# Attention sums on ScalarE, residual add and low part of v on GpSimd

### What does this kernel compute?

```python
x = x + 0.5 * ffn(layernorm(x))
x = x + attn(layernorm(x))
x = x + 0.5 * ffn(layernorm(x))

def attn(x):                                   # 16 heads (H) of 8 (E)
    q, k, v = (x @ q_w.T), (x @ k_w.T), (x @ v_w.T)      # (B, T, H, E)
    lc  = sigmoid(tanh(x @ cs_w1.T + cs_b1) @ cs_w2.T + cs_b2)
    lam = clip(sigmoid(decay) * (1 + 0.2 * lc[..., None]), 0, 0.9995)
    # over time, per head:
    state = state * lam[..., None] + k[..., None] * v[None, :]
    out   = einsum('bhe,bhef->bhf', q, state)
    return out @ o_w.T

def ffn(x):                                    # 128 -> 512 -> 128
    return gelu(x @ binarize(w1).T + b1) @ binarize(w2).T + b2
```

### What was edited?

In attention, ScalarE takes the sum and the sum of squares of each tile of 128 tokens with the accumulator of its activation, in place of VectorE's statistics. The result of a block, turned back, is copied from PSUM by ScalarE (`keep_tokens`) and added to the residual by GpSimd (`add_attn`), in place of VectorE's add. The low part of v is a subtraction on GpSimd (`split_v_lo`) from a kept copy of v, in place of the second projection. c1 is written in four groups of 32 output partitions, each a quarter of the tokens, and c2 reads it with four weights that are zero outside their group. `sum_heads` and `out_proj` are issued in halves, and the uses of `turn` and the work of ScalarE are put into other steps.

```diff
-    ATTN_ORDER = ["in", "c1", "v", "c2", "v_lo", "k", "q", "out"]
+    ATTN_ORDER = ["in", "v", "c1", "c2", "k", "q", "out"]
...
 # GpSimd
+            def add_attn(n):
+                pool.wait_ge(turn_drained, turn_attn(n, "out", n == NB - 1) + 1)
+                rows = slice((n - 1) % NB * TILES, ((n - 1) % NB + 1) * TILES)
+                nc.gpsimd.tensor_tensor(x_res[:, rows, :], x_res[:, rows, :], y_tok[:], ALU.add
+                                        ).then_inc(x_added, 1)
+
+            def split_v_lo(m):
+                pool.wait_ge(v_hi_done, m + 1)
+                if m > 0:
+                    pool.wait_ge(v_moved, 64 * m)
+                nc.gpsimd.tensor_tensor(v_stage[:, 1, :], v_sb[:], v_stage[:, 0, :].bitcast(F32), ALU.subtract
+                                        ).then_inc(v_lo_done, 1)
...
                 for f in range(E):
-                    if f == 4:
+                    if f == 3:
                         inverse_std(NB + n + 2, par)
-                    if f == 6 and not last:
+                    if f == 2 and not last:
+                        split_v_lo(n + 1)
+                    if f == 4 and not last:
                         clip_decay(n + 1, 1 - par)
+                    if f == 7:
+                        add_attn(n)
                     s = n * E + f
                     pool.wait_ge(scan_done, s + 1)
...
 # ScalarE
                 elif what == "v":
                     if n is not None:
+                        act.wait_ge(v_lo_done, n + 1)
                         act.wait_ge(v_moved, 64 * (n + 1))
-                    nc.scalar.copy(v_stage[:, 0, :], turn[:]).then_inc(turn_drained, 1)
-                elif what == "v_lo":
-                    nc.scalar.copy(v_stage[:, 1, :], turn[:]).then_inc(turn_drained, 1)
+                    nc.scalar.copy(v_sb[:], turn[:]).then_inc(turn_drained, 1)
+                    act.wait_ge(turn_drained, use + 1)
+                    nc.scalar.copy(v_stage[:, 0, :], v_sb[:]).then_inc(v_hi_done, 1)
...
+            def sums(n, par):
...
+                for t in range(TILES):
+                    nc.scalar.activation(xn[:, par, t, :], x_res[:, ahead * TILES + t, :], ACT.Identity,
+                                         accum_out=x_sum[:, par, t:t + 1]).then_inc(x_sum_done, 1)
+
+            def square_sums(n, par):
...
+                nc.scalar.mul(neg_mean[:, par, :], x_sum[:, par, :], -1.0 / D).then_inc(neg_mean_done, 1)
+                act.wait_ge(neg_mean_done, n + 1)
+                for t in range(TILES):
+                    ins = nc.scalar.activation(xn[:, par, t, :], x_res[:, ahead * TILES + t, :], ACT.Square,
+                                               bias=neg_mean[:, par, t:t + 1],
+                                               accum_out=square_sum[:, par, t:t + 1])
+                ins.then_inc(square_sum_done, 1)
+
+            def keep_tokens(n, last):
...
+                nc.scalar.copy(y_tok[:].rearrange("p t d -> p (t d)"), turn[:]).then_inc(turn_drained, 1)
...
                             keep_xT(use)
-                    if not last:
-                        for at, what in ((1, "c1"), (2, "v"), (3, "c2"), (4, "v_lo"), (5, "k"), (6, "q")):
-                            if f == at:
-                                project(what, turn_attn(n, what), 1 - par, n)
-                    if f == 2 and not first:
+                        sums(n, par)
+                    if f == 6 and not first:
+                        result_attn(1 - par, n)
+                    if not last and 1 <= f <= 5:
+                        project(ATTN_ORDER[f], turn_attn(n, ATTN_ORDER[f]), 1 - par, n)
+                    if f == 2:
+                        square_sums(n, par)
+                    if f == 4 and not first:
                         keep_heads(n)
-                    if f == 3 and not first:
-                        result_attn(1 - par, n)
-                    if f == 6:
+                    if f == 5:
                         normalise(1, n, par, TILES)
+                    if f == 7:
+                        keep_tokens(n, last)
...
 # VectorE
-                    if f < 2:
-                        next_norm(1, n, par, lambda g, m, p: tile_stats(g, m, p, f * TILES // 2, TILES // 2))
-                    elif f == 2:
-                        next_norm(1, n, par, lambda g, m, p: moments(g, p, range(TILES)))
...
-                    if f == 6:
-                        add_result(turn_attn(n, "out", last), NB - 1 if first else n - 1)
             blocks(dve, attn)
+            dve.wait_ge(x_added, NB)
             blocks(dve, ffn(1))
...
 # TensorE
-                if what == "v_lo":
+                if what == "c1":
+                    for i in range(REP):
+                        ins = nc.tensor.matmul(turn[i * DH:(i + 1) * DH, 0:CHUNK], cs_w1T[:],
+                                               xT[:, i * CHUNK:(i + 1) * CHUNK], start=True, stop=True)
+                elif what == "c2":
+                    for i in range(REP):
+                        ins = nc.tensor.matmul(turn[:, i * CHUNK:(i + 1) * CHUNK], cs_w2T[:, i, :], c1[:],
+                                               start=True, stop=True)
+                else:
+                    w = {"q": projT[:, 0, :], "k": projT[:, 1, :], "v": v_wT[:]}[what]
                     for half in HALVES:
-                        nc.tensor.matmul(turn[:, half], v_wT[:], xT[:, half], start=True, stop=False)
-                        ins = nc.tensor.matmul(turn[:, half], neg_ident[:], v_stage[:, 0, half], start=False,
-                                               stop=True)
...
                     if f == 0:
                         turn_in(turn_attn(n, "in", last), NB + n + 1, 1 - par, shared=first)
-                    if not last and 1 <= f <= 6:
-                        what = ATTN_ORDER[f]
-                        project(what, turn_attn(n, what))
+                    if f == 6 and not first:
+                        out_proj(n - 1, 1)
+                    if not last and 1 <= f <= 5:
+                        project(ATTN_ORDER[f], turn_attn(n, ATTN_ORDER[f]))
+                    if f == 0 and not first:
+                        sum_heads(n - 1, 0, 1)
                     if f == 2 and not first:
-                        sum_heads(n - 1, 1)
-                    if f == 3 and not first:
-                        out_proj(n - 1)
-                    if f == 6:
-                        sum_heads(n, 0)
+                        sum_heads(n - 1, 1, 0)
+                    if f == 4 and not first:
+                        sum_heads(n - 1, 1, 1)
+                    if f == 5 and not first:
+                        out_proj(n - 1, 0)
                     if f == 7:
                         turn_out(turn_attn(n, "out", last), NB + n - 1, 1 - par)
+                        sum_heads(n, 0, 0)
+                    if f == 7 and last:
+                        sum_heads(n, 0, 1)
```

More of the change, by code:

```diff
@@ L22, in macaron @@
     HID = w1.shape[0]
+    REP = P // DH
     TOKENS = SEQS * T
@@ L27, in macaron @@
     NJ = HID // P
+    CHUNK = BLK // REP
     assert D == P and HEADS * E == P and BLK % T == 0 and NB % 2 == 0 and NB >= 4 and NJ % 2 == 0 and E % 4 == 0
@@ L44, in macaron @@
     TURN_ATTN = 2 * NB + 1
-    ATTN_ORDER = ["in", "c1", "v", "c2", "v_lo", "k", "q", "out"]
-    TURN_FFN2 = TURN_ATTN + 6 + len(ATTN_ORDER) * (NB - 1) + 2
+    ATTN_ORDER = ["in", "v", "c1", "c2", "k", "q", "out"]
+    TURN_FFN2 = TURN_ATTN + 5 + len(ATTN_ORDER) * (NB - 1) + 2
     def turn_ffn(phase, n, what):
         if isinstance(n, int) and n == NB - 1 and what == "out":
-            return (TURN_ATTN + 1, TURN_FFN2 + 2 * n)[phase]
+            return (TURN_ATTN, TURN_FFN2 + 2 * n)[phase]
         return (1, TURN_FFN2)[phase] + 2 * n + {"in": 0, "out": 1}[what]
@@ L57, in turn_first @@
     def turn_first(what):
-        return TURN_ATTN + {"v": -1, "v_lo": 0, "c1": 2, "c2": 3, "k": 4, "q": 5}[what]
+        return TURN_ATTN + {"v": -1, "c1": 1, "c2": 2, "k": 3, "q": 4}[what]
     def turn_attn(n, what, last=False):
         order = ["in", "out"] if last else ATTN_ORDER
-        return TURN_ATTN + 6 + len(ATTN_ORDER) * n + order.index(what)
+        return TURN_ATTN + 5 + len(ATTN_ORDER) * n + order.index(what)
     with ExitStack() as ctx:
@@ L82, in macaron @@
         rstd = sb("rstd", [P, 2, TILES])
+        x_sum = sb("x_sum", [P, 2, TILES])
+        neg_mean = sb("neg_mean", [P, 2, TILES])
+        square_sum = sb("square_sum", [P, 2, TILES])
+        y_tok = sb("y_tok", [P, TILES, D])
         minus_half = sb("minus_half", [P, TILES])
@@ L93, in macaron @@
         c2 = sb("c2", [P, BLK])
-        c1 = sb("c1", [DH, BLK])[:]
+        c1 = sb("c1", [P, CHUNK])
         state = sb("state", [P, NP, BLK])
@@ L100, in macaron @@
         v_stage = sb("v_stage", [P, 2, BLK], F32R)
+        v_sb = sb("v_sb", [P, BLK])
         ident = sb("ident", [P, P])
@@ L117, in macaron @@
         projT = sb("projT", [P, 4, P])
```

(141 more changed lines are left out.)

### Where does the old version spend its time?

One profiled execution on the slowest core, in us unless ns is written; L12 is line 12 of the kernel. 1 busy time (PEld: TensorE's weight loads), 2 busy tenths in 40 slices (PEclk: granted clock), 3 DMA queues, 4 the chain that ended last, 5 costly groups with the idle time before them and its releaser, 6 DMA issues.

```text
span 454.9 us, 4783 instructions
## 1 busy us (share of the span) xinstructions
PE 384.0 (84%) x1535; PEld 212.6 (47%) x1535; DVE 408.2 (90%) x729; ACT 267.4 (59%) x341; POOL 242.7 (53%) x183
## 2 busy tenths in 40 slices
PE   0899999988886987986987879869844689999996
PEld 0667777753333233332332332333311247777774
DVE  5999999950898999999999999999999989999863
ACT  2699999975335244453542543535501459999983
POOL 3254333341377587686695785866956863333300
PEclk9999999999969798898998998989978789999999
DMA  9700000021030120110110301101100000112213
GB/s 240 202 1 1 1 1 0 1 58 34 1 71 25 30 62 1 46 46 0 48 46 1 92 2 46 46 2 47 46 2 0 0 0 1 47 46 78 62 48 92
DMA packets 21168, 17.90 MB, mean 39 GB/s; under 512 B 1524, under 2 KB 18968, under 8 KB 21144
## 3 DMA queue, kind: packets, MB, share of 16 engines
q1 hardware_dynamic: 19216, 16.78, 13.9%
q10 hardware_dynamic: 1928, 0.82, 0.7%
HBM read 5.02 MB, written 4.19 MB: 20 GB/s over the span
## 4 chain that ended last, share of the span: by engine, by line
PE 48%; DVE 44%; ACT 5%; issue 1%; DMA 1%; POOL 1%; DVEq 0%; ACTq 0%; POOLq 0%
DVE state L645 23%; DVE work L633 11%; PE turn L784 8%; PE turn L666 6%; PE work L711 6%; PE work L712 6%; PE acc L730 5%; PE acc L726 4%; PE acc L727 4%; DVE bn L536 3%; DVE x_res L570 3%; PE acc L807 2%; PE work L794 2%; PE turn L776 2%; PE acc L815 1%; DVE gelu_lo L590 1%
## 5 line engine op out<-in xcount | busy, mean ns | idle before, releaser
L283 POOL TENSOR_TENSOR qS<-qT,state 128x1024 f32<-128x1024 f32 x64 | 151.1, 2365 | 74.2 <-DVE state L645 74.2
L645 DVE TENSOR_TENSOR_SCAN state<-lam,work 128x1024 f32<-128x1024 f32 x64 | 145.8, 2278 | 4.4 <-DVE work L633 0.5
L633 DVE TENSOR_TENSOR work<-work,kT 128x1024 f32<-128x1024 f32 x64 | 77.4, 1210 | 12.3 <-PE work L794 12.3
L403 ACT ACTIVATE state<-work,b_sb,alpha 128x1024 f32<-128x1024 f32 x64 | 77.3, 1208 | 14.8 <-PE work L712 14.2
L242 POOL TENSOR_SCALAR var_eps<-mean_var 128x8 f32<-128x8 f32 x24 | 25.0, 1042 | 86.2 <-DVE mean_var L546 85.4
L590 DVE TENSOR_TENSOR gelu_lo<-state,gelu_hi 128x1024 fp32r<-128x1024 f32 x48 | 58.3, 1216 | 9.0 <-ACT gelu_hi L414 8.9
L711 PE MATMUL work<-xT_hi,sign1T 128*128 128x512 f32 x128 | 59.9, 468 | 5.6 <-DVE state L645 4.1
L712 PE MATMUL work<-xT_lo,sign1T 128*128 128x512 f32 x128 | 51.7, 404 | 0.0
L794 PE MATMUL work<-xT_hi,pick_v 128*128 128x512 f32 x64 | 26.6, 501 | 24.6 <-DVE state L645 24.4
L389 ACT ACTIVATE xn<-x_res,neg_mean_rstd,rstd 128x128 f32<-128x128 f32 x92 | 37.8, 488 | 8.9 <-POOL neg_mean_rstd L251 8.9
L536 DVE BATCH_NORM_STATS2 bn<-x_res 128x6 f32<-128x128 f32 x192 | 40.0, 278 | 2.8 <-DMA x_res<-in_L_attn_x 2.8
(11 more groups left out here) (94 smaller groups left out, 598.8 us busy)
## 6 DMA issues: line engine op xcount, KB each, us to landing
x_res<-in_L_attn_x SPq DMA_DIRECT2D x8, 512.0 KB, 4.6
xT_hi<-v_stage SPq DMA_DIRECT2D x16, 256.0 KB, 3.1
xT_lo<-v_stage SPq DMA_DIRECT2D x16, 256.0 KB, 3.7
out<-x_res SPq DMA_DIRECT2D x7, 512.0 KB, 3.2
qS<-in_L_ffn_w ACTq DMA_DIRECT2D x2, 256.0 KB
out<-x_res SPq DMA_DIRECT2D x2, 256.0 KB, 2.3
state<-in_L_attn_q_w ACTq DMA_DIRECT2D x1, 64.0 KB, 5.4
state<-in_L_attn_k_w ACTq DMA_DIRECT2D x1, 64.0 KB, 4.9
```

Of the source, the lines that this page charges most:

```text
L283: nc.gpsimd.tensor_tensor(qS[:, f, :], qT[:, par, :], state[:, f % NP, :], ALU.mult).then_inc(qS_done, 1)
L403: nc.scalar.activation(gelu[:, j, :], work[:, j % 2, :], ACT.Gelu, bias=b1_sb[:, j:j + 1], scale=alpha1[:, j:j + 1]).then_inc(work_drained, 1)
L633: nc.vector.tensor_tensor(work[:, f % 2, :], work[:, f % 2, :], kT[:, par, :], ALU.mult).then_inc(kv_done, 1)
L645: nc.vector.tensor_tensor_scan(state[:, f % NP, :], lam[:, par, :], work[:, f % 2, :], 0.0, ALU.mult, ALU.add).then_inc(scan_done, 1)
```

### How fast was the old version?

| | |
|---|---|
| time before | 456.82 us |
| profiled execution, own time | 456.72 us |
| its span | 454.9 us |
| TensorE busy | 384.0 us (84%) |
| VectorE busy | 408.2 us (90%) |
| ScalarE busy | 267.4 us (59%) |
| GpSimd busy | 242.7 us (53%) |
| mean granted TensorE clock | 0.939 of full |
| chain that ended last | PE 48%, DVE 44%, ACT 5% |

### What was predicted before the run?

The prediction took VectorE to bound attention, busy 30.18 us of a 31.06 us block. From 456.8 us it took 20 for eight blocks and 3 at the entry, and added 3 at the exit: about 437 us, range 431 to 447.

### What happened to the run time?

Change in run time: -6.1%.

The changed kernel takes 428.26 us (median of 4 runs, 428.16 to 428.55) against 456.23 us before (4 runs, 455.24 to 457.25): a ratio of 0.9388, 95% interval 0.9363 to 0.9412, or 28.0 us less. The forecast was 437 us.

The account below looks back on a forecast made before the run.

Parts of the forecast that it names:

- Eight blocks, "some 20 us": Attention blocks: with statistics and residual add off VectorE, a block falls from 31.06 to about 28.2 us, saving some 20 us.
- GpSimd and ScalarE keep up: Attention blocks: GpSimd's work rises to about 26.9 us a block, ScalarE's to 22 to 23, both below 28.2.
- TensorE's slots get room: Attention blocks: without the second projection of v and most of c1's 3.3 us, TensorE falls to about 20 us a block.
- Entry, "2 to 4 us gained": Entry into attention: losing the v_lo step and a longer c1 gains 2 to 4 us, summed as 3.
- Exit, "2 to 3 us lost": Exit from attention: the add on GpSimd ahead of the last product loses 2 to 3 us, summed as 3.
- The feared way to end slower: Attention: TensorE waits for ScalarE's 3.9 us runs, GpSimd stalls; blocks of 31.5 us, about 461 us; chance of slower 0.05.

### Why was the prediction too high?

The forecast was 437 us, between 431 and 447, made of 20 us saved in the blocks, 3 us at the entry into attention, and 3 us lost at its exit. The measured 428.26 us lies below the range. The direction and the mechanism of the blocks were right. What failed is the size of two terms and the path of the third: the blocks gave 23.2 us instead of 20, the entry 5.3 instead of 3, and the loss at the exit, put at 3 us, was 0.0, since GpSimd's add there is not on the path that sets the end. All three errors point the same way, and their sum, 8.5 us, is nearly all of the 8.7 us by which the forecast was too high.

The main cause of the measured outcome is that VectorE's work sets the length of an attention block, and the change took 2.90 us a block off it (30.18 to 27.28 us busy). Blocks of 30.7 to 31.4 us became blocks of 28.14 us, and the stage went from 249.69 to 226.50 us. With the statistics put back on VectorE the kernel took 439.34 us, with the residual add put back as well 448.43 us. With VectorE's relief alone, everything on TensorE as before, it took 434.01 us and the same 28.14 us a block.

- **Eight blocks, "some 20 us": 23.2 us.** The forecast read 31.06 us a block and expected about 28.2, which times eight is 22.9. It wrote 20 and gives no reason. The measured block is 28.14 us: eight times a step of 3.51. Of the 23.2 us the statistics are 11.2 and the add 9.4, 20.6 together: "some 20" is what the work itself was worth, but the forecast's own sum does not lead there, so that is luck. The other 2.6 us are waits of VectorE's add for the result that TensorE turned back, in three blocks before, which went with the add; the forecast was read from one block that has no such wait.
- **GpSimd and ScalarE keep up: right.** GpSimd was put at 26.9 us a block and has 26.3 to 26.8; it waits 1.2 us a block for scans. With one more operation of 1.90 us in each block it no longer waits, and the kernel took only 1.0 us longer, since the four state buffers take up the lag. ScalarE was put at 22 to 23 us and has 19 to 20: the forecast added activation and accumulator read, 293 + 186 ns, but they overlap, and the traced pairs start every 0.29 us for the sums and 0.39 us for the squares, 5.4 us a block for sixteen instead of 7.7.
- **TensorE's slots get room: right, and worth 0.4 us in the blocks.** TensorE went from 25.94 to 20.6 or 22.2 us a block, but with VectorE relieved alone and TensorE's work left as it was (24.06 us of a block) VectorE already ran at 28.14 us.
- **Entry, "2 to 4 us gained", taken as 3: 5.3 us.** Here VectorE idles for over 10 us and hides nothing; TensorE and ScalarE take turns at one buffer, and their steps are on the path. 0.3 us of it was there before the entry began (the last normalised block is copied at 90.48 instead of 90.82 us). The second projection of v with its copy, from 97.42 to 100.65 us of the chain before, is gone: VectorE's next add starts at 98.15 instead of 101.89 us, 3.4 us earlier beside those 0.3. c1 and its tanh went from 1.92 + 1.11 to 0.64 + 0.47 us, and from c1's start to c2's tanh it takes 3.53 instead of 5.11 us: 1.6 us. The chain before, then after, from VectorE's add to c1 (the chain counts the add after from 98.24 us, where the operation before it ends):

```profile
101.89 1.23 DVE x_res L570
103.12 0.04 issue
103.17 1.92 PE turn L784 x4
```

```profile
98.24 1.14 DVE x_res L659
99.38 0.04 issue
99.43 0.64 PE turn L862 x8
```

- **Exit, "2 to 3 us lost", taken as 3: 0.0 us.** The mechanism is there, but not on the path. VectorE does wait for GpSimd's add behind the last scan, as the second row below shows (in order of time; the idle before and its releaser stand at the end):

```profile
334.32 2.29 DVE L730 TENSOR_TENSOR_SCAN state<-lam,work 128x1024 f32<-128x1024 f32 x1
337.89 1.65 DVE L625 BATCH_NORM_STATS2 bn<-x_res 128x6 f32<-128x128 f32 x8 [1.29 <-POOL x_res L287]
...
347.37 1.23 DVE L679 TENSOR_TENSOR gelu_lo<-state,gelu_hi 128x1024 fp32r<-128x1024 f32 x1 [1.64 <-ACT gelu_hi L469]
348.62 1.22 DVE L659 TENSOR_TENSOR x_res<-x_res,turn 128x1024 f32<-128x1024 f32 x1
```

VectorE loses 1.29 us and then waits 1.64 us for ScalarE; before, it lost nothing behind the scan and waited 0.66 and 2.08 us for ScalarE. Its add at 348.62 us comes 12.00 us after the last scan; before it came 12.01 us after it (365.15 to 377.16 us). What ends last there is TensorE's row of work (the chain after; the feed-forward part's first matmuls, then the turning of the next block, then the head sums):

```profile
336.66 0.80 PE work L795
...
338.73 1.55 PE turn L750 x8
340.28 1.89 PE acc L893 x16
```

The head sums start at 340.28 us, behind the turning of the next block. GpSimd's last product, delayed by the add, ends at 340.19 us: 0.1 us ahead of them. The forecast priced the delay without asking what its receiver was doing then; that it fitted with 0.1 us to spare is luck.

The feared way to end slower, TensorE waiting in order behind ScalarE's runs of sums, did not occur: the runs took 2.4 us for the sums and 3.2 us for the squares, where the forecast had 3.9, and VectorE waited 0.5 us in all over six blocks.

### What carries over to other kernels?

Where one engine is busy for 30.2 of 30.7 to 31.4 us, nearly all that is taken off it is gained (2.56 of 2.90 us here), and the waits at the operation that went are gained with it, until the next engine's work fills the block. Add up each engine's work for the new block, read several blocks and not one, and do not round the sum without a row for it. The same work on another engine is worth next to nothing there (0.4 us here) but may be worth its full length at the entry, where engines take turns: price stages apart, and ask of a delay what its receiver is doing then. A chain of waits that runs through pieces of "issue" is no proof of a bound; an extra operation on the engine that it names tests it.

### What did the runs show of the hardware?

GpSimd at 26.5 of 28.14 us did not slow VectorE: the scan took 2287 ns and the product 1207 ns, against 2279 and 1211 ns in a block of the kernel before. Both read one operand from PSUM. At the end of the first feed-forward part GpSimd's subtraction for the low part of v overlapped for 0.80 us with a VectorE subtraction of two operands in SBUF; it took 3.04 us, and 2.37 us in attention. GpSimd's addition over 128x8 in the kernel before took 0.25 us in attention and 1.64 us behind the last scan (from 367.68 us), beside such a subtraction and a cast on VectorE; it ended as the cast ended. The Trainium skill's page "SBUF — State Buffer" (section "SBUF: two separate sides") says that the two engines contend for a shared pair of ports only when VectorE runs in a two-port mode or with two SBUF inputs. These traces agree; the contention shows in two overlaps alone.

A GpSimd addition of a tile to itself took 1.90 us where one of two different tiles of the same shape took 2.37 us. Why was not tried.

Blocks of the same 28.14 us were run with a granted TensorE clock of 1.00, the upper of its two levels (2.4 GHz), and of 0.94, a mean with some time at the lower one (1.2 GHz; the granted clock is 0.50 from 245.2 to 246.6 us); TensorE was busy for 20.59 and 22.15 us. With TensorE off the path, this changed nothing in the time of the block.
